# Bias as single-row products ahead of GELU, the last product in two halves, and new instruction orders, in a two-layer gated cross-attention kernel

## The diff under test

The bias is added on TensorE. VectorE inverts the token factors, TensorE transposes the inverse (repeated over 128 columns) into a bank, ScalarE copies it, and a product of one row of it with one row of b1 starts each bank of the first product; the product of the signs is accumulated onto it. GELU reads the bank itself, with the token factor as its scale, and writes the result. The four rows lie at partitions 0, 32, 64 and 96. Of the eight sums of squares, VectorE makes two (tile 1, blocks 1 and 3). The last product of tile 1 is made as two halves of 256 columns in two banks, each added and stored on its own. Besides, some weight pieces go to other raw slots, fillers are moved and their numbers changed, and calls are reordered in the lists of the engines in all stages.

```diff
-RAW_OF = {..., "w11": 1, "w12": RAW_LATE, "d0": 2, "d1": RAW_B,
-          "w13": 0, "w20": RAW_LATE, "d2": 1, "d3": 0, "w21": RAW_LATE, "w22": 2, "w23": 0}
+RAW_OF = {..., "w11": 0, "w12": 2, "d0": 1, "d1": RAW_B,
+          "w13": 2, "w20": 0, "d2": RAW_B, "d3": 2, "w21": RAW_LATE, "w22": 1, "w23": 2}
...
+    SQUARED = [(0, n) for n in range(NS)] + [(1, 0), (1, 2)]
+    RQ = [B[3][:, 0:P], B[0][:, 0:P]]
...
+        def turn_factors(t):
+            pe.wait_ge(per_done, t + 1)
+            if t == 1:
+                pe.wait_ge(exp1_done, 2 * 2 * E1)
+            pe.transpose(RQ[t], per_from_q[:, t:t + 1].to_broadcast([P, P]), ident[:]).then_inc(RQ_full, 1)
+
+        def add_bias(t, blocks_of_h):
+            pe.wait_ge(row_done, t + 1)
+            pe.wait_ge(late_arrived, 2 * 16)
+            if t == 0:
+                pe.wait_ge(*((gelu_done, 2) if blocks_of_h[0] == 2 else (xqt_done, 1)))
+            if t == 1:
+                pe.wait_ge(gelu_done, NS)
+            for n in blocks_of_h:
+                pe.matmul(H[t][n][:], row_from_q[t][32 * n:32 * n + 1, :], b1[32 * n:32 * n + 1, n * 512:(n + 1) * 512],
+                          start=True, stop=False)
...
         def first_product(t, n):
...
-                last = pe.matmul(H[t][n][:], xqt[:, k, :], w1t[:, k, n * 512:(n + 1) * 512], start=k == 0, stop=k == DC - 1)
+                last = pe.matmul(H[t][n][:], xqt[:, k, :], w1t[:, k, n * 512:(n + 1) * 512], start=False, stop=k == DC - 1)
...
+        def last_product(a, half):
+            if half == 0:
+                pe.wait_ge(*((hqt_last, 1) if a else (hqt_done, 3)))
+            own = slice(half * D // 2, (half + 1) * D // 2)
+            for k in range(8 * a, 8 * a + 8):
+                last = pe.matmul(Y_LAST[half][:, 0:D // 2], hqt[1][:, k, :], w2t[:, k, own], start=k == 0, stop=k == IC - 1)
...
         down(7, 0)
-        keep_clock(1, B[3])
-        turn_probs1(0)
         down(7, 1)
+        turn_probs1(0)
         scores1(1)
-        keep_warm()
+        keep_clock(1, B[3])
         turn_probs1(1)
-        values1(0)
+        keep_clock(3, B[3])
         scores1(2)
...
         turn_xq(0)
+        turn_factors(0)
...
         values1(7)
+        add_bias(0, (0, 1))
         first_product(0, 0)
         turn_outputs(1)
         first_product(0, 1)
+        add_bias(0, (2, 3))
         first_product(0, 2)
-        keep_clock(11, PT1[0])
+        keep_clock(0, PT1[0])
         first_product(0, 3)
+        turn_factors(1)
         turn_xq(1)
+        add_bias(1, (0, 1, 2, 3))
         first_product(1, 0)
         first_product(1, 1)
         first_product(1, 2)
         first_product(1, 3)
-        keep_clock(12, PT1[0])
-        keep_clock(4, Y1[1])
+        keep_clock(4, PT1[0])
+        keep_clock(5, Y1[1])
         turn_hq(0, 0)
         turn_hq(0, 1)
-        keep_clock(6, Y1[1])
+        keep_clock(1, Y1[1])
...
-        second_product(1, 0)
-        second_product(1, 1)
+        last_product(0, 0)
+        last_product(1, 0)
+        last_product(0, 1)
+        last_product(1, 1)
...
         def gelu(t, n):
-            own = hf[t][:, n * 512:(n + 1) * 512]
-            act.wait_ge(hb_done, NS * t + n + 1)
-            act.activation(own, own, ACT.Gelu).then_inc(gelu_done, 1)
+            act.wait_ge(per_done, t + 1)
+            act.wait_ge(H_full, NS * t + n + 1)
+            act.activation(hf[t][:, n * 512:(n + 1) * 512], H[t][n][:], ACT.Gelu, scale=from_q[0][:, t:t + 1]).then_inc(gelu_done, 1)
...
-        def add_bias(t, n):
-            dve.wait_ge(H_full, NS * t + n + 1)
-            dve.scalar_tensor_tensor(out=hf[t][:, n * 512:(n + 1) * 512], in0=H[t][n][:], scalar=from_q[0][:, t:t + 1],
-                                     in1=b1[:, n * 512:(n + 1) * 512], op0=ALU.mult, op1=ALU.add).then_inc(hb_done, 1)
+        def invert(t):
+            dve.reciprocal(per_from_q[:, t:t + 1], from_q[0][:, t:t + 1]).then_inc(per_done, 1)
...
+        def square_half(t, n):
...
+            own.done(dve.scalar_tensor_tensor(out=squares[:], in0=part, scalar=1.0, in1=part, op0=ALU.mult, op1=ALU.mult,
+                                              accum_out=sq1[1][:, t, n:n + 1]))
...
         quantise_h(1, 0)
+        finish(0)
         quantise_h(1, 1)
         keep_last()
-        finish(0)
-        finish(1)
+        finish_half(0)
+        finish_half(1)
```

More of the change, by code:

```diff
@@ L270, in build @@
     junk1 = sb(stay, "junk1", [P, D], BF16, **far)
+    squares = sb(stay, "squares", [P, D], BF16, **far)
     NS = 4
+    SQUARED = [(0, n) for n in range(NS)] + [(1, 0), (1, 2)]
     am = sb(stay, "am", [P, TT, NS], **far)
@@ L276, in build @@
         for n in ("am1", "sq_sum", "vf", "rinv", "amn", "ramn", "to_q", "from_q"))
+    per_from_q = sb(stay, "per_from_q", [P, TT], **far)
+    row_from_q = [sb(stay, f"row_from_q{t}", [P, P], **far) for t in range(TT)]
     B = [stay.enter_context(nc.psum_tensor(f"bank{i}", [P, 512], F32)) for i in range(8)]
@@ L479, in _ @@
         sp.dma_start(b2[:], io["L1_ffn_b2"].partition_broadcast(P)).then_inc(late_arrived, 16)
[L480 to L483, removed]
+        for n, (t, own) in enumerate(((0, slice(0, D)), (1, slice(0, D // 2)), (1, slice(D // 2, D)))):
+            sp.wait_ge(y_done, n + 1)
+            sp.dma_start(out[:, t, own], x_even[:, t, own]).then_inc(y_stored, 16)
+        sp.wait_ge(y_stored, 16 * 3)
     @block.gpsimd
@@ L784, in _ @@
         own_keys(0)
+        turn_keys(1)
         own_keys(1)
@@ L798, in _ @@
         project(1, 1)
+        turn_queries(0)
         before_scores()
@@ L801, in _ @@
         keep_started()
-        turn_queries(0)
+        keep_started()
+        keep_started()
+        keep_started()
         for u in range(UNITS):
             prior, ahead = u >= 1, u + 2 < UNITS
-            if u == 0: keep_started()
             scores(u, 0)
             scores(u, 1)
+            if prior: turn_probs(u - 1, 0)
+            if u == 0: keep_started()
+            if u == 1: keep_started()
             if u == 1: keep_started()
@@ L973, in second_product @@
         def second_product(t, a):
-            pe.wait_ge(hqt_done, 2 * t + a + 1) if (t, a) != (1, 1) else pe.wait_ge(hqt_last, 1)
+            pe.wait_ge(hqt_done, 2 * t + a + 1)
             for k in range(8 * a, 8 * a + 8):
                 last = pe.matmul(Y1[t][:], hqt[t][:, k, :], w2t[:, k, :], start=k == 0, stop=k == IC - 1)
+            if a == 1:
+                last.then_inc(Y1_full, 1)
+        def last_product(a, half):
[4 more added lines that the diff above has]
+                last = pe.matmul(Y_LAST[half][:, 0:D // 2], hqt[1][:, k, :], w2t[:, k, own], start=k == 0, stop=k == IC - 1)
             if a == 1:
@@ L1026, in _ @@
         down(1, 0)
+        turn_h(3)
         down(1, 1)
-        turn_h(3)
         down(2, 0)
@@ L1031, in _ @@
         down(2, 1)
+        turn_h(5)
         down(3, 0)
         down(3, 1)
-        turn_h(5)
         down(4, 0)
@@ L1039, in _ @@
         down(5, 1)
-        turn_h(7)
         turn_l1(0)
         down(6, 0)
+        turn_h(7)
         down(6, 1)
@@ L1045, in _ @@
         down(7, 0)
+        down(7, 1)
+        turn_probs1(0)
+        scores1(1)
         keep_clock(1, B[3])
[L1047 to L1050 removed]
         turn_probs1(1)
[L1052 removed]
+        keep_clock(3, B[3])
         scores1(2)
@@ L1057, in _ @@
         turn_probs1(3)
+        values1(0)
+        keep_clock(1, B[3])
         turn_l1(1)
@@ L1060, in _ @@
         turn_probs1(4)
+        keep_clock(1, B[3])
         turn_probs1(5)
         values1(1)
-        keep_clock(1, B[3])
         scores1(4)
         turn_probs1(6)
+        keep_clock(1, B[3])
         turn_probs1(7)
+        sum_values()
         values1(2)
         values1(3)
-        keep_clock(1, B[3])
         scores1(5)
@@ L1072, in _ @@
         turn_probs1(8)
+        keep_clock(1, B[3])
+        scores1(6)
+        turn_probs1(9)
+        turn_probs1(10)
         turn_outputs(0)
-        turn_probs1(9)
-        sum_values()
-        scores1(6)
         keep_clock(1, B[3])
-        turn_probs1(10)
+        values1(4)
         turn_probs1(11)
-        values1(4)
         scores1(7)
@@ L1083, in _ @@
         turn_probs1(13)
+        keep_clock(1, B[3])
         values1(5)
         turn_probs1(14)
-        turn_xq(0)
         turn_probs1(15)
         values1(6)
+        turn_xq(0)
+        turn_factors(0)
         values1(7)
+        add_bias(0, (0, 1))
         first_product(0, 0)
@@ L1236, in _ @@
         keep_tokens(1, T0[1])
+        keep_keys(0)
         first_part("k", 1)
@@ L1246, in _ @@
         first_part("v", 1)
+        keep_values(1)
+        square(0)
+        first_of("q1")
         keep_keys(1)
-        first_of("q1")
-        square(0)
+        keep_values(2)
+        first_of("o0")
         keep_keys(2)
-        open_gates()
         keep_keys(3)
-        keep_values(2)
         keep_values(3)
         square(1)
+        open_gates()
         keep_queries(0)
-        first_of("o0")
```

(122 more changed lines are left out.)

57 lines of the change are left out of this document (23 added, 34 removed).

## The computation

```python
def bit_linear(x, w, b, dim_in):
    x_norm = simple_rms_norm(x, dim_in)
    x_q = activation_quant(x_norm)          # rounded to -128..127, then divided by the scale
    w_q = weight_quant(w)                   # sign(w) * mean(|w|)
    return jnp.einsum('bsd,od->bso', x_q, w_q) + b

def _L1_ffn_ref(x, w1, b1, w2, b2):         # 512 -> 2048 -> 512
    h = bit_linear(x, w1, b1, DIM)
    h = jax.nn.gelu(h, approximate=False)
    return bit_linear(h, w2, b2, INNER)

x = x + jnp.tanh(g_xattn[0]) * _L0_xattn_ref(_layernorm(x), ctx, ...)   # grouped heads, rotary, causal
x = x + jnp.tanh(g_ffn[0]) * _L0_ffn_ref(_layernorm(x), ...)            # silu(g)*u, 2 of 4 kept, down
x = x + jnp.tanh(g_xattn[1]) * _L1_xattn_ref(_layernorm(x), ctx, ctx)   # 16 heads of 32
x = x + jnp.tanh(g_ffn[1]) * _L1_ffn_ref(_layernorm(x), ...)
```

## Baseline

| what | value |
|---|---|
| time, median of 3 runs | 299.86 us (298.86 to 300.32) |
| profiled execution: its own time | 301.57 us |
| profiled execution: span of the slowest core (core 6) | 299.8 us |
| spans of the cores | 291.1 to 299.8 us |
| mean granted TensorE clock, cores 0 to 7 | 0.986 0.984 0.949 0.966 0.951 0.967 0.942 0.954 |
| busy, core 6: TensorE, VectorE, ScalarE, GpSimd | 92%, 66%, 64%, 48% |

### Profiler output for the unedited kernel

The page is one execution under the profiler, slowest core; times in us unless marked ns, Lnnn a source line. Parts: engine busy times, 40 slices in busy tenths (PEclk is TensorE's granted clock), DMA queues, the critical chain, the costliest instruction groups (busy, mean ns, idle before and its releaser), DMA issues. The chain is left out here.

```text
span 299.8 us, 4224 instructions; the slowest of 8 cores (291.1 to 299.8 us)
## 1 busy us (share of the span) xinstructions
PE 275.9 (92%) x1410; PEld 204.0 (68%) x1410; DVE 199.3 (66%) x430; ACT 190.4 (64%) x410; POOL 145.4 (48%) x143
## 2 busy tenths in 40 slices
PE   8889997999999999899979999999699899978994
PEld 3467885778878878676657888788478556653451
DVE  0679976578385575835655479679385665848972
ACT  2477845677577575766452564789696665866770
POOL 0036698998778679768520719480700000412300
PEclk9999889999999999999999889988979966979999
DMA  5989751613041331422089864998842220000001
GB/s 91 277 290 268 258 159 32 196 56 111 31 140 34 109 89 52 142 73 67 2 238 315 288 173 124 265 235 228 240 141 70 86 91 1 2 0 0 3 0 70
DMA packets 8581, 37.82 MB, mean 126 GB/s; under 512 B 1136, under 2 KB 2544, under 8 KB 4976
## 3 DMA queue, kind: packets, MB, share of 16 engines
q1 hardware_dynamic: 8560, 37.56, 42.8%
HBM read 37.03 MB, written 0.52 MB: 125 GB/s over the span
## 5 line engine op out<-in xcount | busy, mean ns | idle before, releaser
L396 POOL TENSOR_TENSOR w_lo<-raw,w_hi 128x512 fp32r<-128x512 f32 x50 | 66.4, 1339 | 22.7 <-ACT w_hi L1145 22.6
L133 PE MATMUL bank<-w_hi,nt_hi 128*128 128x512 f32 x112 | 47.1, 421 | 0.4 <-DVE w_lo L396 0.4
L135 PE MATMUL bank<-w_lo,nt_hi 128*128 128x512 f32 x112 | 46.0, 410 | 0.0
L134 PE MATMUL bank<-w_hi,nt_lo 128*128 128x512 f32 x112 | 46.0, 410 | 0.0
L1145 ACT ACTIVATE w_hi<-raw 128x2048 fp32r<-128x2048 f32 x14 | 26.9, 1919 | 6.2 <-PE bank L135 5.9
L133 PEld LDWEIGHTS bank<-w_hi,nt_hi 128*128 128x128 f32 x112 | 22.6, 202 | 5.5 <-issue 0.8
L1206 ACT ACTIVATE prob<-bank,nmax 128x384 f32<-128x384 f32 (+1 forms) x32 | 20.1, 632 | 9.7 <-DVE nmax L1577 9.7
L135 PEld LDWEIGHTS bank<-w_lo,nt_hi 128*128 128x128 f32 x112 | 22.6, 202 | 4.7
L495 POOL TENSOR_TENSOR rstd<-ve,minus_half 128x1 f32<-128x1 f32 x6 | 3.6, 594 | 45.4 <-DVE ve L1488 45.4
L134 PEld LDWEIGHTS bank<-w_hi,nt_lo 128*128 128x128 f32 x112 | 22.6, 202 | 4.2
L518 POOL TENSOR_SCALAR prob<-prob,rsum 128x384 f32<-128x384 f32 (+1 forms) x32 | 20.2, 640 | 4.8 <-DVE rsum L1582 4.7
(11 more groups left out here) (224 smaller groups left out, 717.2 us busy)
## 6 DMA issues: line engine op xcount, KB each, us to landing
raw<-in_weights SPq DMA_DIRECT2D x18, 1024.0 KB, 6.1
raw<-in_weights SPq DMA_DIRECT2D x8, 512.0 KB, 11.5
raw_late<-in_weights SPq DMA_DIRECT2D x4, 1024.0 KB, 6.6
raw_b<-in_weights SPq DMA_DIRECT2D x2, 1024.0 KB, 11.2
raw<-in_weights SPq DMA_DIRECT2D x4, 256.0 KB, 9.5
raw_d<-in_weights SPq DMA_DIRECT2D x1, 1024.0 KB, 9.8
raw_a<-in_weights SPq DMA_DIRECT2D x1, 1024.0 KB, 12.4
raw_c<-in_weights SPq DMA_DIRECT2D x1, 1024.0 KB, 18.0
```

What stands on the lines that cost most here:

```text
L133: pe.matmul(out, wh, xh, start=(start and k == 0), stop=False)
L134: pe.matmul(out, wl, xh, start=False, stop=False)
L135: last = pe.matmul(out, wh, xl, start=False, stop=(stop and k == len(terms) - 1))
L396: eng.tensor_tensor(lo_of(name)[:, own, :], raw4(name)[:, own, :], hi_of(name)[:, own, :].bitcast(F32), ALU.subtract).then_inc(w_second_po ...
```

## Timing with the edit

Run time went up by 2.9%.

The changed kernel takes 308.02 us (307.46 to 309.66, 4 runs) against 299.88 us; the ratio is 1.0292, with a 95% interval of 1.0236 to 1.0348. It is slower by 2.9%. The ratios leave disturbed runs out (one die over 1% longer than the other at a lower clock, or a time over 1.5% above the fastest); medians and counts of low-clock cores are over all runs, since the clock itself is the subject.

The account below looks back on a forecast made before the run. VectorE, not TensorE, was taken to set the pace in the second feed-forward block. From 299.88 us, 1.1 us came off there (0.7 and 0.4) and 1.1 us for order and clock, giving 297.7 us, range 294.0 to 301.0.

Parts of the forecast that it names:

- Nothing net for the reordered first layer: Layer 0, its reordered engine lists: counted as no net gain or loss in the forecast time.
- A lifted clock from 242 to 258 us: More fillers there can lift the clock of cores 2, 4 and 6: at most about 1.6 us, counted as 1.1 us.
- 1.1 us of gain in the last block: Second feed-forward block: last sizes complete some 0.7 us earlier, last addition 0.4 us shorter; sum 1.1 us.
- the VectorE work that the forecast named as the chain up to 285 us: Second feed-forward block, 271 to 285 us: waits run on VectorE nearly throughout, including two bias additions and a reduction.
- Four bias products of a tile side by side: Last block: four single-row products on four row groups overlap and take about 1.1 us, not 4.
- The last halves: Kernel's end: last addition, 0.75 us, is halved, gaining 0.4 us; finish(0) is hidden behind the first half products.
- The strongest way to be slower: Last block: missing fillers let the clock fall, or row products run one after another; about 302 us.

## Review

### Why the prediction was wrong

The main cause: the new order of layer 0's feed-forward stage, with its raw slots, makes TensorE wait 3.5 us for VectorE at 192 us of every core's time, and after it the granted clock of nearly all cores settles at 0.81 (1.95 GHz) from about 205 us to the end. That order alone, put on the kernel before, cost 1.4%: four executions took 303.29 to 308.40 us, where nineteen of the kernel before on the same chip took 298.21 to 301.73 us. Of its pairs of neighbouring cores 13 of 16 were low (mean clock 0.94 or less), of those of the kernel before 0 of 76. All new orders ahead of the last block together cost 1.8%. With 14 products without a reader in the wait, the same orders ran in 298.61 us, 0.4% faster than before, and 2 of 40 pairs were low. Two cores of the changed kernel that kept their clock (a mean of 0.982) ended at 291.1 and 292.5 us, no later than cores of the kernel before at that mean clock did (291.3 to 297.9 us), so it is slower in clock and not in work.

Point by point:

- **Nothing net for the reordered first layer.** This is the step that failed. The forecast put the new orders of layer 0 at nothing without a reason, and the runs show +1.4% from the feed-forward stage's order and -0.5% from the attention stage's (298.40 against 299.73 us, interval -0.9% to 0.0%). The loss does not show where the orders differ: layer 1's attention began at 229.0 to 232.1 us on the eight cores of the changed kernel and at 227.6 to 233.5 us before. The price came behind it, through the clock.
- **A lifted clock from 242 to 258 us.** The forecast counted 1.1 us of gain for it, and the clock fell instead. It read a spell of 0.69 on one core as something that fillers near it would mend, and bounded the gain by the slowest core without it. The trace of before had the other state in plain sight, 0.81 from 192 to 206 us on core 6, and the prediction did not speak of it. The changed kernel has 0.75 from 242 to 258 us on cores 6 and 7, more fillers and all.
- **1.1 us of gain in the last block.** The gain is there at full clock, but it is 0.2 us. From the end of the attention's last value products to the end of the core, the kernel before took 30.4 to 30.7 us; the new block took 30.2 us on the core of the changed kernel that ran it at full clock throughout. With a spell of 3.4 us at half speed, which seven of eight cores had with the block alone, it took 30.7 to 30.9 us. The additions did leave VectorE, but other work took their place on the chain: the first two bias products (1.08 us), and the load of the table for GELU (1.27 us), which before ran beside the first addition. Of the VectorE work that the forecast named as the chain up to 285 us, the reduction at 285.76 us is not on it: core 6's chain is with TensorE from 285.30 us.
- **Four bias products of a tile side by side.** This held. They took 1.35 us together at 0.81 where two of them took 1.34 us, and 1.14 us at full clock, against an estimate of about 1.1 us. The Trainium skill, page "TensorE: Matmul & The Clock Gate", section "Part 3: Packing small matmuls — row/col tiling", has 3.07 times the speed for four row tiles of 512 columns; two products in 1.34 and four in 1.35 us agree with such overlap.
- **The last halves.** The halved addition is 0.48 us where it was 0.75 us, 0.3 us of gain where 0.4 us was counted. The addition of the first tile, put ahead of the last rounding, was to be hidden. It is not: this addition (0.75 us) and the rounding (0.61 us) are now on the chain.
- **What the block's change did besides.** It moved the path from VectorE to TensorE, where the clock counts. At 0.81 the old block behind the new orders took 33.3 and 33.4 us from the last value products. The new one at 0.81, with half-speed spells as well, took 33.8 to 37.7 us: its 16 first products of tile 1 took 5.6 us on one core, against 3.6 us before. So the changed kernel loses some 3 us more than the orders alone (308.5 against 305.7 us, on different chips).
- **The strongest way to be slower.** It named the block's missing fillers, and row products one after another, at about 302 us. The fillers' part did occur: alone on the kernel before, the new block fell to 0.50 for 13 us on one core of eight, which then took 35.3 us for it. The block alone came out level (ratio 1.0023) and not ahead. The series did not occur. The larger cause was not among the ways named.

How the wait arises can be read but was not tried apart. Two operations that VectorE needs for h took 1.26 and 1.35 us, with GpSimd busy from 188.85 to 194.15 us beside them. The same two took 0.29 and 0.28 us at 174 us of the same core, where GpSimd stood idle. Timeline of VectorE, core 0, changed kernel:

```profile
174.49 0.29 DVE L1761 TENSOR_TENSOR score<-score,c 128x256 bf16<-128x256 bf16 x1
174.70 0.28 DVE L1762 TENSOR_TENSOR score<-score,c 128x256 bf16<-128x256 bf16 x1
...
191.77 1.26 DVE L1761 TENSOR_TENSOR score<-score,c 128x256 bf16<-128x256 bf16 x1
192.96 1.35 DVE L1762 TENSOR_TENSOR score<-score,c 128x256 bf16<-128x256 bf16 x1
```

The Trainium skill, page "SBUF — State Buffer", section "SBUF: two separate sides", says that the two engines lock a pair of ports against each other for whole instructions. The rows agree: each slow one ends about 1.3 us after the one before it, the length of one of GpSimd's operations in that stretch (four in 5.30 us).

What stays open: why this wait brings on a lasting 0.81 and one of equal length at 211 us does not. Behind the first come some 25 us of dense three-pass products, behind the second a thinner stage; that is an observation, no test. Nor is the wait enough by itself. With the same orders six of eight cores of one execution had the wait and no 0.81 after it. On a third chip a kernel with the feed-forward stage's new order and the new block, but the old attention order, had the wait on all eight cores of its profiled execution, no 0.81 on any, and 4 of 20 pairs low over its runs, while the kernel before was itself low in 8 of 28 pairs there. So what is shown is that on two chips the wait's order made the low clock the rule, and that on one of them the filled orders did not have it; what in the chip turns a wait into the 0.81 is not.

### What to carry to other kernels

When all cores run the same program with TensorE over 90% busy, read the granted clock by stretches on every core before counting terms, and note which of its values occur; a state that is visited in short spells before a change can become the rule after it. A wait of a few microseconds at the same place of every core's list, amid dense products, is worth filling with products that nobody reads: here 3.3 us of them, in time that was idle anyway, turned a loss of 1.8% into a gain of 0.4% (two chips, each against the kernel before). When work is taken off one engine, measure the block from a place that both kernels have, so that what was put ahead of it counts too. And a change that takes work off another engine, but puts TensorE on the path, stakes the stage on the clock. Where the clock varies from chip to chip, run the two kernels that are to be compared on the same one.

### What the runs showed of the hardware

- The clock of 0.81 can take a pair of neighbouring cores and leave the rest of the die: in one execution cores 0 and 1 had 0.926 and 0.927 and cores 2 and 3, on the same die, 0.983 and 0.982. Its onsets agree within a pair to 0.3 us (changed kernel: cores 0 and 1 at 205.5 and 205.7 us, cores 2 and 3 at 204.3 and 204.5 us, each from its own start). In other executions all four cores of a die were low (0.892, 0.896, 0.838 and 0.829 in one of 316.09 us).
- It can last: 90 to 100 us, to the end of the kernel, through half-speed spells and gaps of 1 to 2 us, after each of which it was 0.81 again and not 1.00.
- Dense products bring it on in one run and not in another. It began on core 6 of the kernel before at 167.5 us, after 7 us with TensorE busy all the time at 1.00 and no wait ahead; 1.00 was held on core 0 of the filled orders from 150 to 206 us with TensorE busy 54.8 of 56 us (41.45 + 3.67 + 9.67).
- The half speed around a wait is over in 3 to 7 us; where the 0.81 follows in the changed kernel, it comes 3 to 6 us after the return to full speed. One core went to 0.81 with no half speed in between.
